# Other work of ScalarE and VectorE moved to slot ends, and one subtraction moved to GpSimd, in an attention kernel

### What is the reference?

```python
xa = x.reshape(b, c, S, ah, S, aw).transpose(0, 2, 4, 3, 5, 1).reshape(b, A, L, c)
qkv = jnp.einsum('balc,adc->bald', xa, W_in) + b_in[None, :, None, :]
q, k, v = jnp.split(qkv, 3, axis=-1)
...
scores = jnp.einsum('balhd,bamhd->bahlm', q * scale, k)
attn = jax.nn.softmax(scores, axis=-1)
o = jnp.einsum('bahlm,bamhd->balhd', attn, v).reshape(b, A, L, c)
o = jnp.einsum('balc,adc->bald', o, W_out) + b_out[None, :, None, :]
y = o + xa
mu = jnp.mean(y, axis=-1, keepdims=True)
var = jnp.mean((y - mu) ** 2, axis=-1, keepdims=True)
y = (y - mu) * jax.lax.rsqrt(var + EPS) * gamma + beta
```

### What was edited?

ScalarE makes `x_hi` after the fourth exponential of slot 1, no longer before the first one (in the round before the first pair, at slot 0). The two squares stand together after slot 9, the two affine steps after slot 25; the second centring and the second rescaling of VectorE go from before to after the maxima of slots 9 and 25. `x_lo` is made by GpSimd, between the first and the second tile's additions of a round's first step, no longer by VectorE in slot 1. VectorE's spreading of the reciprocal root goes from slot 19 to slot 17. Two waits are added (for the low part before a transfer into its source, for a memset).

```diff
-X_HIGH, X_LOW = {(1, 0): (0, 1)}, {(1, 0): (0, 1)}
-CENTRE, SQUARES = {(8, 2): (0,), (9, 0): (1,)}, {(9, 0): (0,), (9, 4): (1,)}
-SPREAD = (19, 2)
-RESCALE, AFFINE = {(24, 2): (0,), (25, 0): (1,)}, {(25, 0): (0,), (25, 4): (1,)}
+X_HIGH = {(1, 4): (0, 1)}
+
+X_FIRST = {(0, 0): (0, 1)}
+CENTRE, SQUARES = {(8, 2): (0,), (9, 2): (1,)}, {(9, 4): (0, 1)}
+SPREAD = (17, 2)
+RESCALE, AFFINE = {(24, 2): (0,), (25, 2): (1,)}, {(25, 4): (0, 1)}
...
                     sp.wait_ge(x_freed, turn.filled("mean", 0) + 1)
+                    if NEXT in has:
+                        sp.wait_ge(x_lo_made, CT * (p + 2))
                     spread_stat()
...
             pool.memset(k_stack[QROWS:ROWS, :, :, :].bitcast(F32), 1.0).then_inc(const_made, 1)
+            pool.wait_ge(const_made, 5)
...
+            def x_low(p):
+                for t in range(CT):
+                    pool.wait_ge(x_hi_made, p.at(CT, t + 1))
+                    pool.tensor_tensor(x_lo[:, t, :], x_raw[:, t, :], x_hi[:, t, :].bitcast(F32), ALU.subtract
+                                       ).then_inc(x_lo_made, 1)
+
             def emit(turn):
                 p = turn.pair
                 if CUR not in turn.has:
                     if LAST in turn.has:
                         root(turn)
+                    if NEXT in turn.has:
+                        x_low(p.plus(1))
                     return
...
                     for t in range(1, ADDS[s] + 1):
+                        if NEXT in turn.has and (s, t) == (0, 2):
+                            x_low(p.plus(1))
...
                 if NEXT in turn.has:
-                    for t in X_HIGH.get((u, place), ()):
+                    for t in (X_FIRST if turn.edge(-1) else X_HIGH).get((u, place), ()):
...
-                if NEXT in turn.has:
-                    for t in X_LOW.get((u, place), ()):
-                        dve.wait_ge(x_hi_made, nxt.at(CT, t + 1))
-                        dve.tensor_tensor(x_lo[:, t, :], x_raw[:, t, :], x_hi[:, t, :].bitcast(F32), ALU.subtract
-                                          ).then_inc(x_lo_made, 1)
```

More of the change, by code:

```diff
@@ L606, in others @@
             def others(turn, u, place):
-                last, nxt = turn.pair.plus(-1), turn.pair.plus(1)
+                last = turn.pair.plus(-1)
                 projected(turn, u, place)
```

### What does the profiler show before the change?

How to read it: one execution, slowest core, us unless ns; L and a number is a source line. 1 busy time by engine, 2 the same in 40 slices (tenths; PEclk the granted TensorE clock), 3 DMA queues, 4 the chain that set the end, 5 groups by cost and what they waited for, 6 DMA issues and landing times.

```text
span 4358.2 us, 62442 instructions
## 1 busy us (share of the span) xinstructions
PE 4170.6 (96%) x23200; PEld 2383.2 (55%) x23200; DVE 3226.4 (74%) x3333; ACT 2706.6 (62%) x4868; POOL 3733.1 (86%) x1865
## 2 busy tenths in 40 slices
PE   8999999999999999999999999999999999999996
PEld 5555555555555555555555555555555555555552
DVE  6777777777777777777777777777777777777774
ACT  3666666666666666666666666666666666666664
POOL 3988888888889888888888898888888888988886
PEclk8999999999999999999999999999999999999998
DMA  5323234323243232343332432323432324323221
GB/s 163 78 70 80 68 82 98 86 66 89 70 98 93 71 81 64 83 98 91 75 74 71 97 93 70 80 67 82 112 86 68 75 68 97 93 72 82 65 71 44
DMA packets 173198, 356.57 MB, mean 82 GB/s; under 512 B 32992, under 2 KB 72032, under 8 KB 172896
## 3 DMA queue, kind: packets, MB, share of 16 engines
q1 hardware_dynamic: 172896, 352.58, 33.2%
HBM read 77.21 MB, written 38.27 MB: 26 GB/s over the span
## 4 chain that ended last, share of the span: by engine, by line
PE 84%; DVE 8%; ACT 4%; issue 3%; DMA 0%; SPq 0%; ACTq 0%; POOLq 0%; POOL 0%; DVEq 0%
PE ps_s L672 23%; PE ps_o L700 22%; PE ps_m L687 18%; PE ps_x L765 6%; DVE row_neg L641 5%; PE ps_x L746 4%; PE ps_x L776 3%; PE ps_x L724 3%; PE ps_x L730 3%; ACT probs L521 2%; ACT x_hi L495 1%; PE ps_x L754 1%; DVE y L625 1%; DVE y L622 1%; DVE parts L558 1%
## 5 line engine op out<-in xcount | busy, mean ns | idle before, releaser
L521 ACT ACTIVATE probs<-ps_s 128x512 f32<-128x512 f32 x4096 | 2285.4, 598 | 1401.8 <-PE ps_s L672 1395.3
L444 POOL TENSOR_TENSOR sums<-sums,probs 128x1024 f32<-128x1024 f32 x1280 | 3006.9, 2386 | 135.7 <-ACT probs L521 135.7
L641 DVE TENSOR_REDUCE row_neg<-ps_m 128x1 f32<-128x1024 f32 x2048 | 2442.5, 1215 | 690.8 <-PE ps_m L687 678.3
L672 PE MATMUL ps_s<-q_stack,k_stack 98*128 98x512 f32 x4096 | 1603.7, 446 | 137.5 <-ACT probs L521 129.4
L672 PEld LDWEIGHTS ps_s<-q_stack,k_stack 98*128 98x128 f32 x4096 | 732.4, 188 | 882.1 <-ACT probs L521 446.7
L687 PE MATMUL ps_m<-k_stack,q_stack 96*128 96x512 f32 x4096 | 1138.1, 398 | 5.8 <-DVE row_neg L641 2.8
L444 POOL TENSOR_TENSOR sums<-probs 128x512 f32<-128x512 f32 x512 | 661.0, 1323 | 451.3 <-ACT probs L521 449.9
L700 PE MATMUL ps_o<-probs,v 128*32 128x512 f32 x8192 | 999.9, 606 | 0.0
L687 PEld LDWEIGHTS ps_m<-k_stack,q_stack 96*128 96x128 f32 x4096 | 768.8, 190 | 199.9 <-DVE row_neg L641 40.1
L700 PEld LDWEIGHTS ps_o<-probs,v 128*32 128x32 f32 x8192 | 215.7, 110 | 453.7 <-issue 407.9
L584 DVE STREAM_TRANSPOSE stat_t<-ps_x 128x512 f32<-128x512 f32 x127 | 91.0, 717 | 224.1 <-PE ps_x L730 224.1
(11 more groups left out here) (102 smaller groups left out, 2058.2 us busy)
## 6 DMA issues: line engine op xcount, KB each, us to landing
q_stack<-parts SPq DMA_DIRECT2D x256, 256.0 KB, 4.1
k_stack<-parts SPq DMA_DIRECT2D x256, 256.0 KB, 4.5
scratch<-in_x SPq DMA_DIRECT2D x32, 1024.0 KB, 5.1
q_stack<-parts SPq DMA_DIRECT2D x256, 128.0 KB, 4.4
k_stack<-parts SPq DMA_DIRECT2D x256, 128.0 KB, 4.0
y<-in_x SPq DMA_DIRECT2D x32, 1024.0 KB, 5.2
scratch<-stat_q SPq DMA_DIRECT2D x256, 128.0 KB, 2.7
out_y<-y SPq DMA_DIRECT2D x32, 1024.0 KB, 4.0
```

The source lines that it names most:

```text
L444: pool.tensor_tensor(acc, first, probs[:, u % PRING, cols], ALU.add).then_inc(summed, 1)
L521: act.activation(probs[:, u % PRING, j * HALF:(j + 1) * HALF], ps_s[:, j % 2, :], ACT.Exp, scale=SCALE).then_inc(exp_done, 1)
L641: dve.tensor_reduce(row_neg[:, step % 2, c:c + 1], ps_m[:, c % 2, :], mybir.AxisListType.X, ALU.max, negate=True).then_inc(chunk_maxed, 1)
L672: pe.matmul(ps_s[:, j % 2, :], k_stack[0:ROWS, s // 2, j, t * P:(t + 1) * P], q_stack[0:ROWS, s // 2, s % 2, j, :], start=True, stop=True) ...
```

### How fast was the old version?

| | before |
|---|---|
| time, median of three runs | 4356.31 us |
| the profiled execution's own time | 4360.04 us |
| its span | 4358.2 us |
| granted TensorE clock, mean share | 0.987 |
| TensorE busy | 4170.6 us, 96% |
| GpSimd busy | 3733.1 us, 86% |
| VectorE busy | 3226.4 us, 74% |
| ScalarE busy | 2706.6 us, 62% |
| score matmuls' idle time before them | 137.5 us, of it 129.4 for exponentials |
| one `x_hi` activation (ScalarE, 128x1024) | 1048 ns |
| one `x_lo` subtraction (VectorE, 128x1024) | 1222 ns |
| one square, one affine step (ScalarE, 128x1024) | 1071 ns, 1253 ns |
| one centring, one rescaling (VectorE, 128x1024) | 1217 ns, 1218 ns |
| one addition into `sums` (GpSimd, 128x1024) | 2387 ns |

### What did the forecast say?

The prediction took TensorE, busy 96% of the span, to set the time, with waits for ScalarE's exponentials to recover. 31 x 4.0 - 3 = 121 us less gave 4235 us, range 4202 to 4290.

### Faster or slower?

Run time went down by 2.4%.

The changed kernel takes 4250.87 us (median of five runs, 4248.23 to 4251.73) against 4356.31 us before: a ratio of 0.9756, with a 95% interval of 0.9743 to 0.9769. The profiled execution has a span of 4249.9 us and a granted clock of 0.990.

A forecast was written before the change was run, and what follows sets the result against it.

The forecast's parts named there:

- At most 5.3 us a round to win: TensorE's three waits for exponentials (slots 1, 9, 25), 3.8 us a pair, plus 3 x 0.5 us of slower score matmuls: most recoverable.
- A quarter of it kept back, 1.3 us: Slots 9 and 25: VectorE's maxima and parts subtraction come first, so the second square or affine may end tenths into the next slot.
- GpSimd's two subtractions, put at 4.8 us, hidden: GpSimd's new work in the first step: 4.8 us, expected hidden because that step ends 9 us before the row sum needs it.
- VectorE 2.4 us lighter a round: VectorE, rid of the two subtractions that go to GpSimd, loses 2.4 us of work a pair, off the path.
- Some 3 us lost at the start: At the kernel's start, GpSimd's subtractions were to cost some 3 us, once.

### Why was the prediction right?

The prediction (4235 us, 4202 to 4290) was right: 4250.87 us. The main cause of the gain is the one that it named. ScalarE's other work stood ahead of exponentials that TensorE needed next; behind the fourth exponential of an odd slot it lies under work that TensorE has queued there, the products with `v` and a row sum. In a regular round TensorE's waits for exponentials fell from 3.8 to 1.6 us, and the round from 132.8 to 129.65 us. With the squares, the affine step and VectorE's steps before them moved alone, the kernel took 4274.16 us, 83 of the 105 us; with `x_lo` given to GpSimd alone it took 4373.83 us, 17 us more than before. The last 23 us (4274.16 to 4250.87) needed `x_hi`'s late place and GpSimd's `x_lo` together: with all places moved but `x_lo` left on VectorE it took 4307.83 us.

- *At most 5.3 us a round to win (3.8 of waits and three times 0.5 of slower score pairs).* Well sized: in a kernel that held GpSimd back and cut one tile of its additions, so that none ran beside the centring and the rescaling, a round took 127.8 us and had no wait, 5.0 us below the regular round of before.
- *A quarter of it kept back, 1.3 us.* The place was right: the second square and the second affine step end in the next slot. The size and the reason were short. Given back were 1.85 us a round (129.65 against the 127.8 of that kernel), and the prediction put it down to the two maxima and the subtraction queued ahead on VectorE. These alone leave no wait: with the same VectorE list and GpSimd kept away, none was left. The missing term is a stretch, 1.22 to 1.87 us, of a subtraction or multiplication with both inputs in SBUF, beside GpSimd's additions. Before, it fell into the gap in which GpSimd waited for the new step's first exponentials (5.92 us at slot 9).
- *GpSimd's two subtractions, put at 4.8 us, hidden.* Right for the path: they take 4.72 us, and no row sum waits for them. But they weren't free: the first step's additions end later and lie beside the first centring (1.69 us against 1.22), and slots 8 to 11 take 17.39 us, where they take 16.89 with `x_lo` left on VectorE.
- *VectorE 2.4 us lighter a round.* Only 0.9 (100.15 to 99.27 us of busy time), since the stretch took most of it back.
- *Some 3 us lost at the start.* Not there: TensorE's first wait for `x_lo` grew from 12.0 to 14.1 us, yet the first row sum's part over `sums` starts at 105.1 us against 105.65.
- *Left out: the clock.* In seven rounds before, TensorE ran at half the granted clock for some 3 us behind a wait at slot 25 or slot 9, 1.4 us each, 10 us in all; after, none of the 29 rounds between the first and the last shows it.

So 31 x 3.11 + 10 = 106 us against the forecast 31 x 4.0 - 3 = 121: too much a round by 0.9 us, 28 us in all, of which the clock and the loss at the start that didn't come made up 13. That the forecast was off by only 16 us is luck to that extent.

### What carries over to other kernels?

When an engine feeds TensorE through a short buffer, put its side work where TensorE has long work of its own queued, and look two slots on: a step moved behind its producer may only shift the wait. Before moving VectorE work with two SBUF inputs, look at what GpSimd does at the new time; an idle gap of GpSimd is a good place, and filling the gap has a price on VectorE. An engine at 93% can take more work and stay hidden, but it can no longer be held back: two holds of 5.27 us a round made it, with VectorE, set the pace (131.0 us a round against 129.65).

### What did the hardware show that was not expected?

VectorE's subtraction of two SBUF operands of 128x1024 took 1.22 us while GpSimd stood and 1.87 to 1.89 us beside GpSimd's additions; GpSimd's four additions of 128x512 went from 5.0 to 6.1 us beside one such instruction and to 6.5 us beside parts of two. The Trainium skill's page "SBUF — State Buffer", section "Who interferes with whom", says that a VectorE instruction with two SBUF inputs contends with a GpSimd instruction that reads SBUF, and that a reduction does not; the traces agree on the first. The row maxima took 1215 ns before and 1214 ns after, with GpSimd busier, but they read PSUM, so no run here shows a reduction that reads SBUF. The Trainium skill's same page, section "SBUF: two separate sides", says that whichever starts first gets the shared ports for the whole instruction and that the other is blocked fully. Slot 9 after agrees, instruction by instruction:

```profile
1916.54 1.27 POOL L459 TENSOR_TENSOR sums<-probs 128x512 f32<-128x512 f32 x1
1917.03 1.87 DVE L632 TENSOR_TENSOR y<-y,scratch 128x1024 f32<-128x1024 f32 x1
1917.78 2.26 POOL L459 TENSOR_TENSOR sums<-probs 128x512 f32<-128x512 f32 x1
```

The ends are at 1917.81, 1918.90 and 1920.04 us: the centring ends 1.09 us behind the addition before it, the next addition 1.14 us behind the centring, each a little less than it takes alone (1.22 and some 1.29 us). That is what each waiting in turn for the other's instruction would leave, and it makes both look longer. A longer addition costs VectorE more: beside one of 128x1024, with GpSimd held back, the first centring took 2.95 us.

In the kernel before, the granted clock fell to half in seven of the 29 rounds between the first and the last, in five behind a wait of 1.58 us at slot 25 and in two behind one of 1.40 or 1.41 us at slot 9. All 29 rounds have both waits, of 1.58 or 1.59 and 1.40 or 1.41 us. The seven are every fourth round; why those is open.
